# Deformable convolution on one core: the four corner rows of an item weighed by one VectorE multiply and added by one VectorE reduce, weights in PSUM

## The edit

One TENSOR_TENSOR multiplies all corner rows of an item in place in `g` (128 x 1536) by the weights, read from PSUM and repeated along the 128 channels; one TENSOR_REDUCE adds the four corners of each unit and channel into `acc`, reading `g` with the corner as the innermost dimension. `wt` moves from SBUF into the bank `PA[1]`. ScalarE's part of the item is gone. The semaphore `sum_step` counts two for an item. Some waits that others already imply are left out: of the gathers on the previous chunk, of `copy_cols` on `conved`, of the last add on `turned`. TensorE signals `conved` only for those items that something waits for.

```diff
@@ buffers @@
-        wt = sb("wt", [P, 2, 4, TILES, 9])
+        wt = PA[1][:, 0:2 * 4 * TILES * 9].rearrange("p (n q t k) -> p n q t k", n=2, q=4, k=9)
@@ gpsimd, before a gather of item (c, i) @@
-                        pl.wait_ge(lerped, (first_item(c - 1) + used + 1) * LERP)
+                        if first_item(c - 1) + used > first_item(c) + i - LEAD:
+                            pl.wait_ge(sum_step, (first_item(c - 1) + used + 1) * 2)
@@ tensor @@
-                last.then_inc(conved, 1)
+                if i in conv_signals(c):
+                    last.then_inc(conved, 1)
...
-                pe.wait_ge(lerped, (s + 1) * LERP)
+                pe.wait_ge(sum_step, (s + 1) * 2)
@@ scalar @@
                 act.wait_ge(turned, s + 1)
-                if s >= TURNS:
-                    act.wait_ge(conved, s - TURNS + 1)
                 nc.scalar.activation(cols[:, s % TURNS, 0:size], TP[s % 2][:, 0:size], ACT.Copy).then_inc(copied, 1)
...
-            def scale_item(c, i):
-                s = first_item(c) + i
-                act.wait_ge(gathered[i], landed(c, i))
-                if s > 1:
-
-                    act.wait_ge(lerped, (s - 1) * LERP)
-                for n, (k, t) in enumerate(items(c)[i]):
-                    last = nc.scalar.activation(PA[s % 2][:, n * P:(n + 1) * P], g[:, k, t, 0, :], ACT.Copy, scale=wt[:, c % 2, 0, t, k:k + 1])
-                last.then_inc(scaled, 1)
@@ vector @@
-            def lerp_item(c, i):
+            def sum_item(c, i):
                 units = items(c)[i]
                 s = first_item(c) + i
+                (k, t), size = units[0], len(units)
+
+                if size > 1 and units[1][0] == k:
+                    corners, weights = g[:, k, t:t + size], wt[:, c % 2, :, t:t + size, k].rearrange("p q u -> p u q")
+                else:
+                    corners, weights = g[:, k:k + size, t], wt[:, c % 2, :, t, k:k + size].rearrange("p q u -> p u q")
+                if i == 0:
+                    dve.wait_ge(wt_ready, part_count(c))
                 dve.wait_ge(gathered[i], landed(c, i))
-
-                dve.wait_ge(scaled, s + 1)
-                for q in range(1, 4):
-                    if q > 1:
-                        dve.wait_ge(lerped, s * LERP + q - 1)
-                    if q == 3 and s >= SUMS:
-                        dve.wait_ge(turned, s - SUMS + 1)
-                    for n, (k, t) in enumerate(units):
-                        a = PA[s % 2][:, n * P:(n + 1) * P]
-                        last = nc.vector.scalar_tensor_tensor(acc[:, s % SUMS, n, :] if q == 3 else a, g[:, k, t, q, :],
-                                                              wt[:, c % 2, q, t, k:k + 1], a, ALU.mult, ALU.add)
-                    last.then_inc(lerped, 1)
+                nc.vector.tensor_tensor(corners, corners, weights.unsqueeze(3).to_broadcast([P, size, 4, P]), ALU.mult).then_inc(sum_step, 1)
+                dve.wait_ge(sum_step, 2 * s + 1)
+                nc.vector.tensor_reduce(acc[:, s % SUMS, 0:size, :], corners.rearrange("p u q c -> p u c q"), AX.X, ALU.add).then_inc(sum_step, 1)
```

More of the change, by code:

```diff
@@ L8 @@
 ACT = mybir.ActivationFunctionType
+AX = mybir.AxisListType
 P = 128
@@ L27 @@
 RSTEPS = 4 + 2 * NEWTON
-LERPS = 3 * TILES
 STEPS = 6
@@ L37 @@
 TILE_ROWS = 3
-LERP = 3
 LEAD = 4
@@ L117, in landed, with conv_signals, convs_to @@
     return 16 * sum(len(items(e)[i]) for e in range(c + 1) if i < len(items(e)))
+def conv_signals(c):
+    shift = (TILES - 1) * len(TAP_SETS) if c in BY_TILE else 0
+    tiles = [(t + 1) * len(TAP_SETS) - 1 for t in range(TILES - 1)] if c == ALL - 1 else []
+    return sorted({shift, len(items(c)) - 1, *tiles})
+def convs_to(c, i=None):
+    i = len(items(c)) - 1 if i is None else i
+    assert i in conv_signals(c)
+    return sum(len(conv_signals(e)) for e in range(c)) + conv_signals(c).index(i) + 1
 BANDS = 4
@@ L233, in build @@
         gathered = [sem(f"gathered{i}") for i in range(max(len(items(c)) for c in range(ALL)))]
-        scaled = sem("scaled")
-        lerped = sem("lerped")
+        sum_step = sem("sum_step")
         turned = sem("turned")
@@ L549, in scale_weights @@
                 if b > 1:
-                    act.wait_ge(conved, first_item((b - 1) * CHUNKS))
+                    act.wait_ge(conved, convs_to((b - 1) * CHUNKS - 1))
                 nc.scalar.activation(wcs[:, b % 2].rearrange("p k c -> p (k c)"), wconv[:].rearrange("p k c -> p (k c)"),
@@ L574, in copy_v @@
                 if c:
-                    act.wait_ge(conved, first_item(c - 1) + (1 if c - 1 not in BY_TILE else (TILES - 1) * len(TAP_SETS) + 1))
+                    act.wait_ge(conved, convs_to(c - 1, (TILES - 1) * len(TAP_SETS) if c - 1 in BY_TILE else 0))
                 nc.scalar.activation(vt[:], VT, ACT.Copy).then_inc(v_copied, 1)
@@ L588, in copy_out_tile @@
                 lo, hi = t * P, (t + 1) * P
-                act.wait_ge(conved, first_item(ALL) if t == TILES - 1 else first_item(ALL - 1) + (t + 1) * len(TAP_SETS))
+                act.wait_ge(conved, convs_to(ALL - 1, None if t == TILES - 1 else (t + 1) * len(TAP_SETS) - 1))
                 nc.scalar.activation(o[:, (ALL - 1) * CP + lo:(ALL - 1) * CP + hi], co_bank(ALL - 1, t)[:, lo:hi],
@@ L593, in copy_out @@
             def copy_out(c):
-                act.wait_ge(conved, first_item(c + 1))
+                act.wait_ge(conved, convs_to(c))
                 nc.scalar.activation(o[:, c * CP:(c + 1) * CP], CO[c % 2][:, 0:CP], ACT.Identity, bias=params[:, 0:1]).then_inc(out_copied, 1)
-            def scale_item(c, i):
-                s = first_item(c) + i
-                act.wait_ge(gathered[i], landed(c, i))
-                if s > 1:
-                    act.wait_ge(lerped, (s - 1) * LERP)
-                for n, (k, t) in enumerate(items(c)[i]):
-                    last = nc.scalar.activation(PA[s % 2][:, n * P:(n + 1) * P], g[:, k, t, 0, :], ACT.Copy, scale=wt[:, c % 2, 0, t, k:k + 1])
-                last.then_inc(scaled, 1)
             for i in (1, 3):
@@ L622, in _ @@
             copy_u(0)
-            act.wait_ge(wt_ready, 1)
-            scale_item(0, 0)
             scale_weights(0)
@@ L633, in _ @@
                 prep = b < B
-                act.wait_ge(wt_ready, part_count(c))
                 for k in range(1 if c == 0 else 0, len(items(c))):
-                    scale_item(c, k)
                     while copies <= first_item(c) + k - copy_lag(c):
@@ L842, in _ @@
                 for k in range(len(items(c))):
-                    lerp_item(c, k)
+                    sum_item(c, k)
                     if c and k == (2 if c in BY_TILE else 7):
```

## The computation

```python
def corner(yi, xi, wgt):
    valid = (yi >= 0) & (yi < Hin) & (xi >= 0) & (xi < Win)
    v = img[:, clip(yi), clip(xi)]
    return v * (wgt * valid)[None]
cols = (corner(y0, x0, (1 - ly) * (1 - lx)) + corner(y0, x0 + 1, (1 - ly) * lx)
        + corner(y0 + 1, x0, ly * (1 - lx)) + corner(y0 + 1, x0 + 1, ly * lx)) * mask
out = einsum("bckhw,ock->bohw", cols, wk) + b_conv
...
x = x + relu(batch_norm(out))          # first layer, on group_norm(x); the offsets come from a 3x3 conv
x = x + conv3x3(group_norm(x)) + bias  # second layer
```

## Baseline

| | before |
|---|---|
| median of 3 runs | 971.67 us (969.88 to 975.37) |
| profiled execution | 974.24 us, span 972.3 us |
| granted TensorE clock, mean | 0.81 |
| busy: PE / DVE / ACT / POOL | 688.5 / 721.9 / 377.1 / 669.0 us |
| DMA, whole span | 181.51 MB, mean 187 GB/s |

### Its profile

One profiled execution on the slowest core, in us unless ns is written; L12 is line 12 of the kernel. 1 busy time (PEld: TensorE's weight loads), 2 busy tenths in 40 slices (PEclk: granted clock), 3 DMA queues, 4 the chain that ended last, 5 costly groups with the idle time before them and its releaser, 6 DMA issues.

```text
span 972.3 us, 10757 instructions
## 1 busy us (share of the span) xinstructions
PE 688.5 (71%) x2380; PEld 337.0 (35%) x2380; DVE 721.9 (74%) x2662; ACT 377.1 (39%) x1026; POOL 669.0 (69%) x731
## 2 busy tenths in 40 slices
PE   7767766776775766766577586576667766669998
PEld 5332322322222322322223233222222223457776
DVE  3778877777788787678698687677767878766664
ACT  3434345343433435344343344343343334443210
POOL 3777777677777777677777766777777777726551
PEclk9888779779878977877977877787797785679999
DMA  7776777677667667577667766776766777600111
GB/s 281 236 205 201 207 210 203 185 209 205 206 206 211 211 205 210 176 210 210 199 205 207 212 190 181 209 204 207 210 202 200 207 209 210 210 21 37 50 58 52
DMA packets 55972, 181.51 MB, mean 187 GB/s; under 512 B 10980, under 2 KB 11492, under 8 KB 55524
## 3 DMA queue, kind: packets, MB, share of 16 engines
q0 software_dynamic: 51840, 169.91, 59.4%
q1 hardware_dynamic: 3780, 10.32, 2.9%
q10 hardware_dynamic: 288, 0.59, 0.2%
HBM read 176.06 MB, written 4.72 MB: 186 GB/s over the span
## 4 chain that ended last, share of the span: by engine, by line
PE 29%; POOL 22%; DMA 16%; issue 15%; DVE 11%; ACT 6%; DVEq 0%; ACTq 0%; POOLq 0%; SPq 0%
POOL g L348 22%; DMA g<-corner_table,idx 15%; PE CO L441 6%; DVE PA L817 5%; PE TP L452 5%; ACT PA L604 4%; PE OMT L401 4%; PE TP L524 2%; PE PA L524 2%; PE CO L524 2%; PE CO L427 2%; DVE acc L817 2%; ACT cols L585 2%; PE OMT L524 1%; PE VU L524 1%
## 5 line engine op out<-in xcount | busy, mean ns | idle before, releaser
L348 POOL DMA_INDIRECT g<-corner_table,idx x648 | 613.2, 946 | 234.5 <-issue 169.5
L817 DVE SCALAR_TENSOR_TENSOR PA<-g,wt,PA 128x128 f32<-128x128 f32 x1296 | 376.6, 352 | 162.3 <-ACT PA L604 153.9
L604 ACT ACTIVATE PA<-g,wt 128x128 f32<-128x128 f32 x648 | 204.9, 357 | 352.4 <-DMA g<-corner_table,idx 299.4
L452 PE MATMUL TP<-ident,acc 128*128 128x128 f32 x648 | 141.2, 337 | 267.9 <-ACT cols L585 243.8
L441 PE MATMUL CO<-cols,wcs 128*128 128x384 f32 (+1 forms) x504 | 227.5, 554 | 0.0
L452 PEld LDWEIGHTS TP<-ident,acc 128*128 128x128 f32 x648 | 82.1, 166 | 408.3 <-issue 313.8
L817 DVE SCALAR_TENSOR_TENSOR acc<-g,wt,PA 128x128 f32<-128x128 f32 x648 | 186.9, 345 | 7.7
L401 PE MATMUL OMT<-xn,woff 128*27 128x384 f32 (+2 forms) x450 | 188.5, 529 | 1.7 <-ACT mask L566 0.7
L585 ACT ACTIVATE cols<-TP 128x384 f32<-128x384 f32 (+1 forms) x217 | 101.3, 467 | 15.3 <-PE TP L452 15.3
L441 PEld LDWEIGHTS CO<-cols,wcs 128*128 128x128 f32 x504 | 94.3, 242 | 25.0 <-issue 17.7
L401 PEld LDWEIGHTS OMT<-xn,woff 128*27 128x27 f32 x450 | 36.8, 110 | 114.8 <-issue 110.7
(11 more groups left out here) (125 smaller groups left out, 514.5 us busy)
## 6 DMA issues: line engine op xcount, KB each, us to landing
g<-corner_table,idx POOLq DMA_INDIRECT x648, 3.7
out_dram<-x SPq DMA_DIRECT2D x16, 288.0 KB, 2.1
x<-x_dram SPq DMA_DIRECT2D x3, 1152.0 KB, 5.5
wconv<-wconv_dram SPq DMA_DIRECT2D x1, 576.0 KB, 5.2
w<-w_dram SPq DMA_DIRECT2D x1, 576.0 KB, 8.0
x<-x_dram ACTq DMA_DIRECT2D x1, 384.0 KB, 5.1
x<-x_dram SPq DMA_DIRECT2D x1, 384.0 KB, 4.8
x<-x_dram ACTq DMA_DIRECT2D x1, 192.0 KB, 3.5
```

The lines of the kernel that those rows point to most:

```text
L348: pl.indirect_dma_start(out=g[:, k, t].rearrange("p q c -> p (q c)"), out_offset=None, in_=tab_d, in_offset=bass.IndirectOffsetOnAxis(ap=i ...
L452: last = nc.tensor.transpose(TP[s % 2][:, n * P:(n + 1) * P], acc[:, s % SUMS, n, :], ident[:])
L604: last = nc.scalar.activation(PA[s % 2][:, n * P:(n + 1) * P], g[:, k, t, 0, :], ACT.Copy, scale=wt[:, c % 2, 0, t, k:k + 1])
L817: last = nc.vector.scalar_tensor_tensor(acc[:, s % SUMS, n, :] if q == 3 else a, g[:, k, t, q, :], wt[:, c % 2, q, t, k:k + 1], a, ALU.mul ...
```

## A guess before measuring

VectorE was to become the bound at 3.92 us an item, just above GpSimd's 3.86: +13 us over 216 items, plus 9 us for bursts, so 972 + 22 = 994 us, range 962 to 1025.

## On the chip

Run time went up by 23.0%.

| | before | after |
|---|---|---|
| median | 973.24 us (969.88 to 975.37, 8 runs) | 1195.94 us (1195.39 to 1198.31, 8 runs) |
| after / before | | 1.2297, 95% interval 1.2278 to 1.2315 |
| span of the profiled execution | 972.3 us | 1194.9 us |
| busy: PE / DVE / ACT / POOL | 688.5 / 721.9 / 377.1 / 669.0 us | 774.3 / 1116.0 / 182.3 / 668.6 us |
| granted TensorE clock, mean | 0.81 | 0.726 |

The page of the kernel after, parts 4 and 5, which answer to the gathers of the earlier trace rows and the VectorE groups of the earlier trace rows. Part 5's columns: busy us, mean ns of one | idle time before the group, and what ended it.

What follows compares the result with a forecast made beforehand.

Steps and rivals of the forecast that it cites:

- The bound moves to VectorE: Gather stage: VectorE at 3.92 us an item becomes the bound, just above GpSimd's 3.86, adding 13 us over 216 items.
- The multiply at about 1.755 us: VectorE's new multiply of 1,536 elements: 1.6 + 0.155 = 1.755 us an item.
- The add at the same 1.755 us: VectorE's strided add of 1,536 elements: assumed to keep the same rate, 1.755 us, 3.5 us an item for both instructions.
- The rest of the sum, 994 us: Whole kernel: 972 us before plus 22 us, of which 13 us for VectorE's items and 9 us for bursts.
- fewer signals save nothing: Signals and ScalarE: less work on ScalarE and fewer signals were to save nothing on this path.
- The 9 us for bursts: Statistics and indices: bursts no longer hidden with both engines nearly full and gathers only four items ahead, 9 us added.
- The way to the other side: VectorE's long instructions overlap fixed costs, 3.6 us an item; GpSimd's bare issue saves 24 us, 948 us; faster overall 0.25.

## Looking back

### Why the prediction was wrong

**Main cause of the outcome.** The kernel went from 973.24 to 1195.94 us because the reduce reads each item's 1,536 elements with the four corners innermost, 512 bytes apart, and VectorE takes 2.76 us for that instead of 1.75. With four neighbouring channels in each sum, and nothing else changed, it takes 1.753 us and the kernel 985.88 us. So 210 of the 223 us are the reading order. Work of other engines does not explain them: the reduces that ran after the last gather, with GpSimd and the DMA engines idle, had the slow rate too.

**The bound moves to VectorE: right.** The forecast was that VectorE would be the engine that sets the pace. After the change it is busy 197.25 of 200 us in the middle of the items, and GpSimd idles 294 us until transposes that wait for VectorE. The long reduce alone would have brought that about; but with the dense reading VectorE is still busy 195.91 of 200 us, so the step holds without it.

**The multiply at about 1.755 us: right, on thin rows.** It takes 1.74 us for 1,536 elements, with the weights broadcast from PSUM. The forecast came from 1.04 ns an element and 0.155 us a start, which lie within 0.01 us of the two rows it used (0.557 us for 384 elements, 0.446 us for 288) but do not follow from them: a line through just these two, of different operations, has 1.16 ns and 0.11 us, and gives 1.89 us. The three sizes of the multiply itself (0.68, 1.20 and 1.74 us for 512, 1,024 and 1,536 elements) bear out 1.04 ns and about 0.15 us.

**The add at the same 1.755 us: the step that failed.** The prediction gave the reduce, which reads the four corners 512 bytes apart, the same length as the multiply. It called this an assumption, as no row before had such an add, yet its range (962 to 1025 us) left the assumption no room. The term was 1.755 us and measured 2.76; over 216 items that is 1.005 x 216 = 217 us by the durations, and 210 us by the kernel with the dense reading. The time missed by 1195.94 - 994 = 202 us, as the rest of the sum was 8 us too high. A dense row can't price an instruction that reads in another order: the rows used (on x, w and w_mix) walk their operands along memory or at steps of 8 bytes. A rival that the rows did allow, an add at a lower rate, was never priced and got no part of the range. The Trainium skill, SBUF — State Buffer, section "Door 1: The DMA port swizzle", says that SBUF has lines of 16 bytes, that a line needs at least two hits for the full rate, and that each access that crosses to a new line pays. The runs agree for sums of four: at steps of 4 and 8 bytes 1.75 us, from 16 bytes on 2.73 to 2.87 us. The same note gives 4 fp32 as the step that is still free; four fp32 are 16 bytes, and that step took 2.87 us here. Nor do the runs agree for sums of two, where each element lies 512 bytes from the last and 768 elements still take 0.96 us. The measurement decides in both.

**That a reduce is slow as such: not so.** Read densely, the reduce took 1.753 us and the multiply 1.743 us for the same 1,536 elements. What was slower was the order, and a multiply whose reads and writes both went in that order took 2.77 us as well. The Trainium skill, VectorE: DVE Perf Modes, section "Rules for kernel authors", tells authors to expect only the base rate (1x) of a reduce and calls it the slowest operation of VectorE. The first agrees with the dense reduce, which ran at the multiply's rate; the second these runs do not bear out for fp32.

**The rest of the sum, 994 us: nearly right.** With the dense reading in the reduce the kernel took 985.88 us, 1.0112 of the kernel before. The two instructions of an item took 3.45 us from start to start in that trace, where the sum had 3.51. The statement that fewer signals save nothing was wrong: the left-out waits and signals alone, on the kernel before, gave 966.65 us, 0.9923 of it with an interval of 0.9896 to 0.995, some 7 or 8 us. What they are worth in the changed kernel was not measured. The comparison leaves about 985.88 - 966.65 = 19 us that the two long instructions lose even at the full rate against the nine short ones with ScalarE's help. That fits VectorE's work, 2 x 1,536 elements with two starts in place of 9 x 128 with nine. The 9 us for bursts were not measured by themselves.

**The way to the other side, 948 us where GpSimd's issue sets the time: not reached by the change.** It was to come from fixed costs that overlap in the long instructions. They don't overlap by much (3.45 us for two of 1.75). Only with the reduce cut to two corners of four, 0.96 us, VectorE fell below GpSimd, GpSimd waited 187.6 us for its own issue and only 14.0 us for transposes, and the kernel took 953.19 us in its one run. The floor had been placed about 5 us too low.

**Where the loss is in the chain.** After the change an item takes 1.74 + 2.76 us less a small overlap, 4.45 us, and with indices and statistics 4.88 us (184 items between 101.0 and 999.6 us), against 3.86 before. 216 x (4.88 - 3.86) = 220 us, the measured 223. TensorE's granted clock was lower (0.726 against 0.81), but little of the time hung on it: the chain of work that ended last spends 83% in VectorE and 9% in TensorE.

### What to carry to other kernels

Price an access pattern by its order, not only by its count: look at what lies between one element and the next in the innermost dimension, and do not take a dense row for an instruction that takes one element from each of four rows in turn. If the bounding engine's new instruction has no row of its own, price it at the slower rate as a rival and let the range reach it. And when nine short instructions become two long ones, count elements as well as starts: here even at the full rate 3,072 elements and two starts cost VectorE 3.45 us an item against 2.61 us for nine of 128, and the work and the wait that ScalarE was rid of did not make up for it.

### What the runs showed of the hardware

- A VectorE reduce of fp32 from SBUF, sums of four elements: 1.75 us for 1,536 at 4 or 8 bytes apart; 2.87 us at 16 and 32 bytes; 2.73 us at 64; 2.76 us at 128, 256 and 512. The small steps just over the edge were the slowest.
- Sums of two elements 512 or 1,024 bytes apart ran at the full rate (0.96 us for 768); sums of three, 512 bytes apart, cost 9% more (1.47 us for 1,152 against 1.35); sums of four, six and twelve some 1.6 times as much (2.76, 2.75 and 2.74 us for 1,536).
- The slow rate hardly varied from sample to sample (2750 to 2810 ns for 184 reduces in the stretch from 100 to 1000 us, with gathers under way; 2.76 us at 1073.84 us, with the DMA engines idle). Why two rows are free and four are not is not shown by these runs.
- Leaving out waits that others already imply, and the signals that nothing then waits for, took the kernel before to 0.9923 of its time (interval 0.9896 to 0.995); which of them did it is not shown.
